# Row folds of a contextual-attention stage: last tile folded out of place, strip copies on one engine

**Trace summary.** How to read it: one execution, slowest core, us unless ns; L and a number is a source line. 1 busy time by engine, 2 the same in 40 slices (tenths; PEclk the granted TensorE clock), 3 DMA queues, 4 the chain that set the end, 5 groups by cost and what they waited for, 6 DMA issues and landing times. The chain is left out here.

```text
span 3394.5 us, 60487 instructions
## 1 busy us (share of the span) xinstructions
PE 3046.7 (90%) x25663; PEld 1390.5 (41%) x25663; DVE 2620.3 (77%) x2633; ACT 2433.2 (72%) x2978; POOL 232.5 (7%) x323
## 2 busy tenths in 40 slices
PE   5789999996978999997878999999688999999678
PEld 4543333334834333333744333333473433333355
DVE  4847998996657989988574899899675798989823
ACT  3329999994418999996424999998541899999520
POOL 1000000000000000000000000000000000000000
PEclk9899999996989999998788999999699999999879
DMA  0004565551002555553000555554100356555389
GB/s 29 0 1 110 122 128 116 126 122 63 1 0 63 116 127 122 127 117 102 14 0 12 114 126 122 119 128 104 63 1 0 75 116 127 121 121 127 87 294 365
DMA packets 66032, 325.12 MB, mean 96 GB/s; under 512 B 15488, under 2 KB 15904, under 8 KB 34512
## 3 DMA queue, kind: packets, MB, share of 16 engines
q0 software_dynamic: 36608, 251.67, 33.4%
q1 hardware_dynamic: 27984, 60.97, 5.3%
q10 hardware_dynamic: 1152, 8.39, 0.6%
HBM read 64.69 MB, written 21.43 MB: 25 GB/s over the span
## 5 line engine op out<-in xcount | busy, mean ns | idle before, releaser
L1255 DVE TENSOR_TENSOR S<-S,ring 128x2048 f32<-128x2048 f32 x736 | 1686.8, 2292 | 200.7 <-ACT ring L1234 153.5
L1234 ACT ACTIVATE ring<-ps 128x1536 f32<-128x1536 f32 x1024 | 1483.6, 1449 | 0.0
L1167 PE MATMUL ps<-ring,V 128*32 128x512 f32 x8192 | 1083.6, 605 | 11.3 <-DVE inverse_over_qlo L1263 11.3
L1232 ACT ACTIVATE ring<-ps 128x512 f32<-128x512 f32 x1024 | 613.7, 599 | 63.8 <-PE ps L1156 61.5
L1156 PEld LDWEIGHTS ps<-qhi,khi 32*128 32x128 f32 x4096 | 196.7, 182 | 873.8 <-ACT ring L1232 821.8
L1156 PE MATMUL ps<-qhi,khi 32*128 32x512 f32 x4096 | 520.3, 497 | 20.4 <-ACT ring L1232 12.6
L1156 PE MATMUL ps<-qlo,khi 32*128 32x512 f32 x4096 | 415.9, 393 | 0.0
L1156 PE MATMUL ps<-qhi,klo 32*128 32x512 f32 x4096 | 414.2, 393 | 0.0
L1167 PEld LDWEIGHTS ps<-ring,V 128*32 128x32 f32 x8192 | 165.7, 108 | 398.9 <-issue 361.5
L1141 POOL DMA_DIRECT2D M<-ring x192 | 161.4, 841 | 1447.5 <-ACT ring L1234 762.6
L832 PE MATMUL ps<-C,XT 128*128 128x512 f32 x512 | 220.8, 593 | 5.8 <-DVE C L748 5.8
(11 more groups left out here) (254 smaller groups left out, 2473.9 us busy)
## 6 DMA issues: line engine op xcount, KB each, us to landing
M<-ring POOLq DMA_DIRECT2D x224, 1024.0 KB, 7.3
W<-in_L_ffn_weight_dram POOLq DMA_DIRECT2D x16, 1024.0 KB, 10.4
W<-in_L_ffn_weight_dram SPq DMA_DIRECT2D x16, 1024.0 KB, 15.6
X<-in_x_dram SPq DMA_DIRECT2D x20, 512.0 KB, 5.3
t_scratch<-X SPq DMA_DIRECT2D x4, 2048.0 KB, 8.5
inverse_over_qlo<-zi_scratch SPq DMA_DIRECT2D x112, 64.0 KB, 4.6
tin<-t_scratch SPq DMA_DIRECT2D x3, 2048.0 KB, 12.4
out_dram<-tin ACTq DMA_DIRECT2D x6, 1024.0 KB, 7.0
```

The source lines that it names most:

```text
L1167: last = nc.tensor.matmul(ps[h * D:(h + 1) * D, 7, :], V[:, kt, h * D:(h + 1) * D], PR[:, t % PBUFS, h * BANK:(h + 1) * BANK], start=(kt = ...
L1232: nc.scalar.activation(PR[:, t % PBUFS, 0:BANK], ps[:, 0, :], ACT.Exp, scale=SCALE1).then_inc(sem("exp_done"), 1)
L1234: nc.scalar.activation(PR[:, t % PBUFS, BANK:H * BANK], ps[:, s:s + 3, :].rearrange("p a n -> p (a n)"), ACT.Exp, scale=SCALE1).then_inc(s ...
L1255: nc.vector.tensor_tensor(dst, dst, PR[:, t % PBUFS, :], ALU.add).then_inc(sem("tile_added"), 1)
```

**Old kernel.**

| | before |
|---|---|
| median of 3 runs | 3405.64 us (3403.35 to 3407.68) |
| the profiled execution: time, span | 3396.33 us, 3394.5 us |
| mean granted TensorE clock | 0.939 |
| PE busy | 3046.7 us, 90% |
| DVE busy | 2620.3 us, 77% |
| ACT busy | 2433.2 us, 72% |
| POOL busy | 232.5 us, 7% |

**Task.**

```python
def forward(X, mask):                      # X: group-normed image
    deconv_W = extract_patches(X, 4, 2, 1)       # 4x4 patches, stride 2
    Xd = X[:, :, ::2, ::2]                       # 32 x 32 positions
    conv_W = extract_patches(Xd, 3, 1, 1)
    ...
    scores = jnp.einsum('bpcuv,blcuv->blp', Xp, Wn).reshape(B, L, h, w)
    yi = scores * mm
    yi = jax.nn.softmax(yi * SCALE, axis=1) * mm
    T = jnp.einsum('blij,blcuv->bcijuv', yi, deconv_W)
    canvas = canvas.at[:, :, r[:, None, :, None], c[None, :, None, :]].add(T)
    return canvas[:, :, 1:1 + H, 1:1 + W] / 4.0
...
x = x + _L0_conv_ref(_gn(x), L0_conv_mask)
t = t + _L1_attn_ref(_ln_t(t), ...)              # self-attention, 4 heads, 4096 tokens
t = t + _L1_ffn_ref(_ln_t(t), ...)               # 64 experts, top 8 tokens each
```

**Patch.** The fold of row tile 7 (`LT - 1`) writes to `last_rows`, two bands in the memory of `kept`, in place of `C[i]`, and the products of that tile read the bands. ScalarE makes the three strip copies of `C[1]` as well as those of `C[0]`. VectorE waits for the copies and for the cleared first strip only ahead of the fold of tile 0, and the semaphore `unfolded_used` is gone.

```diff
--- before.py
+++ after.py
@@ -108,7 +108,7 @@
                   "key_ready", "key_high", "key_split", "value_ready", "value_out", "turned_sel", "kept_sel",
                   "pooled_done", "pooled_kept", "columns_folded", "exps_turned", "exps_normed", "gram_kept",
                   "mask_ready", "mask_turned", "mask_kept", "moved_on", "parity_ready", "pasted", "rows_folded", "scores_ready", "scores_scaled",
-                  "shifted_ready", "source_kept", "source_turned", "turned_out", "unfolded_used", "added",
+                  "shifted_ready", "source_kept", "source_turned", "turned_out", "added",
                   "bias_in", "canvas_added", "channel_stats", "first_done", "gelu_done",
                   "group_stats", "heads_normed", "lanes_ready", "logits_ready", "norms_ready", "norms_rooted",
                   "out_stored", "outputs_ready", "outputs_turned", "margins", "parts_ready", "projected", "projection_added",
@@ -641,6 +641,8 @@
         xs = C[1][:].rearrange("p r a c -> p (r a c)")[:, 0:4 * (LT + 1) * P].rearrange("p (a i n) -> p a i n", a=2, i=2)
 
         kept = xg[:].rearrange("p r c -> p (r c)")
+        band = (PAD - 1) * LOW
+        last_rows = [kept[:, i * band:(i + 1) * band].rearrange("p (r c) -> p r c", c=LOW) for i in range(2)]
         kept_at = [0]
         for l in range(LT - 1):
             kept_at.append(kept_at[-1] + (LT - 1 - l) * P)
@@ -735,17 +737,16 @@
 
                 dve.wait_ge(sem("columns_folded"), 2 * LT)
                 dve.wait_ge(sem("consts"), 3)
-                for q in range(ROWS - 1):
-                    nc.vector.tensor_copy(nextq[1][(q + 1) * LOW:(q + 2) * LOW], C[1][q * LOW:(q + 1) * LOW, 0:PAD - 1, LT - 1, :]).then_inc(sem("moved_on"), 1)
-                dve.wait_ge(sem("moved_on"), 2 * (ROWS - 1))
-                dve.wait_ge(sem("consts"), 5)
-                dve.wait_ge(sem("unfolded_used"), 1)
                 for t in range(LT - 1, -1, -1):
+                    if t == 0:
+                        dve.wait_ge(sem("moved_on"), 2 * (ROWS - 1))
+                        dve.wait_ge(sem("consts"), 5)
                     for i in range(2):
                         if t < LT - 1:
                             dve.wait_ge(sem("rows_folded"), 2 * (LT - 1 - t) + i - 1)
                         above = C[i][:, 0:PAD - 1, t - 1, :] if t else nextq[i][:]
-                        nc.vector.tensor_tensor(C[i][:, 1:PAD, t, :], C[i][:, 1:PAD, t, :], above, ALU.add).then_inc(sem("rows_folded"), 1)
+                        into = C[i][:, 1:PAD, t, :] if t < LT - 1 else last_rows[i]
+                        nc.vector.tensor_tensor(into, C[i][:, 1:PAD, t, :], above, ALU.add).then_inc(sem("rows_folded"), 1)
 
                 for i in range(2):
                     for a in range(2):
@@ -822,14 +823,13 @@
                 pe.wait_ge(sem("columns_folded"), 2 * LT)
                 for i in range(2):
                     for n in range(2):
-                        last = nc.tensor.matmul(ps[:, 4 + 2 * i + n, :], XT[:, 1, i, LT, :], C[i][:, 16 * n + 1:16 * n + 17, LT - 1, :], start=True, stop=False)
-                last.then_inc(sem("unfolded_used"), 1)
+                        nc.tensor.matmul(ps[:, 4 + 2 * i + n, :], XT[:, 1, i, LT, :], C[i][:, 16 * n + 1:16 * n + 17, LT - 1, :], start=True, stop=False)
                 for t in range(LT - 1, -1, -1):
                     for i in range(2):
                         pe.wait_ge(sem("rows_folded"), 2 * (LT - 1 - t) + i + 1)
                         for a in range(2):
                             for n in range(2):
-                                last = nc.tensor.matmul(ps[:, 4 * a + 2 * i + n, :], XT[:, a, i, t, :], C[i][:, 16 * n + 1 + a:16 * n + 17 + a, t, :],
+                                last = nc.tensor.matmul(ps[:, 4 * a + 2 * i + n, :], XT[:, a, i, t, :], (C[i][:, 16 * n + 1 + a:16 * n + 17 + a, t, :] if t < LT - 1 else last_rows[i][:, 16 * n + a:16 * n + 16 + a, :]),
                                                         start=(a == 0 and t == LT - 1), stop=(t == 0))
                                 if t == 0:
                                     last.then_inc(sem("pasted"), 1)
@@ -889,9 +889,10 @@
 
                 act.wait_ge(sem("columns_folded"), 2 * LT)
                 act.wait_ge(sem("consts"), 3)
-                for q in range(ROWS - 1):
-                    nc.scalar.activation(nextq[0][(q + 1) * LOW:(q + 2) * LOW], C[0][q * LOW:(q + 1) * LOW, 0:PAD - 1, LT - 1, :],
-                                         ACT.Copy).then_inc(sem("moved_on"), 1)
+                for i in range(2):
+                    for q in range(ROWS - 1):
+                        nc.scalar.activation(nextq[i][(q + 1) * LOW:(q + 2) * LOW], C[i][q * LOW:(q + 1) * LOW, 0:PAD - 1, LT - 1, :],
+                                             ACT.Copy).then_inc(sem("moved_on"), 1)
 
 
 def bound_logits(nc, sem, chain_of, ps, ones, wq, wk, bq, bk, bounded, kept_bytes):
```

**Outcome.** The edit hardly moved the run time (-0.23%).

| | before | after |
|---|---|---|
| median of 16 runs each | 3403.64 us (3392.23 to 3408.71) | 3393.78 us (3391.38 to 3399.74) |
| ratio, 95% interval | | 0.9977 (0.9969 to 0.9986) |
| profiled execution: time, span | 3396.33, 3394.5 us | 3392.37, 3390.6 us |
| mean granted TensorE clock | 0.939 | 0.937 |

The kernel became faster by 0.23%, 7.8 us by the ratio; the medians themselves lie 9.9 us apart. The runs of before spread over 16 us, those of after over 8 us.

What follows compares the result with a forecast made beforehand. TensorE was taken to bound the contextual stage's closing part, with VectorE's additions waiting for its products; starting folded products 1.61 us sooner an image saves 6.4 us in all, giving 3399.2 us, range 3396.0 to 3403.5.

Steps and rivals of the forecast that it cites:

- The mechanism inside the stage: Closing part of the contextual stage: the first row fold's wait leaves TensorE idle 1.45 us an image, 5.8 us over four.
- The folds stayed ahead of the products: First fold ends near 153.1, about four microseconds before TensorE wants it; folds 1.18 us apart each feed 3.4 us of work.
- the six copies: ScalarE's strip copies in the contextual stage: 1.10 us each, 6.6 us in all, ending near 158.5.
- the fold of tile 0 was not held up by them: ScalarE's copies end near 158.5, long before the fold of row tile 0, which would start near 168.3.
- the strip copies give nothing by themselves: VectorE's three copies, 3.79 us, already lay under the unfolded products, so moving them gains nothing by itself.
- The feared cost: Unbroken work delays TensorE's clock rise by 8 passes an image: 13.7 us more, kernel 3412.9 us; no row makes it likely.
- 1.61 us an image times four: First folded pass could start at 157.27 in place of 158.88, after the last unfolded one: 6.4 us in all, 0.19%.
- the stage's later work and the barrier behind it move forward unchanged: After the folded products start sooner in the contextual stage, everything later shifts with them, keeping the 1.61 us an image.

Runs made afterwards that it cites:

- the padded kernel: The kernel before plus one unused VectorE addition of about 0.6 us per image in the routing, ahead of its closing copy: 3395.63 us, ratio 0.9984.

**Why the prediction was wrong.**

The forecast was 3399.2 us (3396.0 to 3403.5), 6.4 us less than before; the measured median is 3393.8 us, at a ratio of 0.9977, 7.8 us less. That the two savings lie near each other is luck: the measured one comes in the main from something that the forecast did not have.

**What held.** The mechanism inside the stage came as forecast. TensorE's idle stretch of 1.45 us an image between the unfolded and the folded products is gone; the first folded pass followed the unfolded ones 0.43 us after the start of the last one. The folds stayed ahead of the products, the six copies took 6.61 us where 6.6 had been worked out, and the fold of tile 0 was not held up by them. That the strip copies give nothing by themselves inside the stage was right too: with three of them back on VectorE the kernel took 3394.1 us. The feared cost, a later rise of the clock under unbroken work, did not come.

**The step that failed: 1.61 us an image times four, with "the stage's later work and the barrier behind it move forward unchanged".** The time saved in the stage is not what the kernel gained. With only the wait for the unfolded products put back in the changed kernel, the idle stretch is there again and the stage is 1.7 us longer an image, 6.9 us in four, and the kernel took 3394.9 and 3395.0 us on two chips, ratios of 0.9982 and 0.9985 to the kernel before. Beside the 0.9977 of the full change that leaves 1.7 and 2.7 us for the stretch, and the intervals overlap. With five products more ahead of the unfolded ones, the same wait made the stage 6.9 us longer in all and the kernel 2.4 us by the ratios. The trace shows where the saving goes: with the wait, self-attention (from VectorE's first to its last addition into `S`) has a granted clock of 1.00 in the 10 us around its first addition and takes 495.7 us; without it, the clock fell to its low level just ahead of self-attention in every image, the same 10 us have 0.71, and it takes 497.5 us. So this is a low phase that the ordinary image of the kernel before does not have there, and it takes back what the stage saved: an ordinary pass of the loop, from one image's first unfolded product to the next one's, took 798.3 to 798.5 us before (797.2 or 797.3 just ahead of a late image, of which below) and 798.3 to 798.9 us after. Both kernels have a stretch ahead of self-attention in which TensorE is busy for only about half the time (3.1 of 6 us without the wait, 2.9 of 6 us with it); why the clock fell behind it in the one and not in the other was not isolated.

**The main cause of the measured gain** is that the change takes the loop out of a pattern in which images reach the unfolded products too early for the rise of TensorE's clock. In an ordinary image the eight passes of these products took 5.4 to 5.7 us; in such a *late* one (the clock rises late in it) they took 6.3 to 6.5 us, self-attention's first addition came 2.9 us later, and self-attention, at a granted clock of 0.67 in place of 1.00 at its start, took 2.2 us longer. All three profiles taken of the old timing (two of the kernel before, one with the out-of-place fold alone, which took the time of before, ratio 0.9999) show a pass of the loop of 797.2 to 797.4 us and then a late image, which costs a pass of about 802 us or, as the last image, 615.3 to 615.4 us up to the last addition of self-attention instead of 610.2 to 611.0. Every kernel that gained held its passes at 798.3 to 799.2 us once under way, and had no late image but the first. The strongest number: the kernel before with 0.6 us of useless addition in the routing of every image (the block behind self-attention), and nothing else changed, took 3395.6 us where the kernel before took 3400.1, ratio 0.9984 (0.9974 to 0.9993), with no late image after the first. By adding up it should have been 2.4 us slower. One late image, the first, was left in its profile, which took 3397.9 us; half of its ten executions took 3390.4 to 3393.7 us. So the gain can be had without any saving in the stage, and each of three small shifts gives most of it: longer routing, the wait gone, or the three copies on ScalarE with the wait kept (the bands alone gave 0.9999). The last is off the path in the stage, and self-attention is 0.6 us longer with it (495.7 against 495.1 us at full clock), about the padding's size. That this is how it works was not tested by itself.

The Trainium skill, page "TensorE: Matmul & The Clock Gate", Part 1, calls what gates the clock free-running: "it doesn't reset when your kernel starts". By that rule the rise is not tied to the kernel's own work and can fall in different places from one execution to the next. The traces agree, and show it from one image to the next as well: the unfolded passes of the kernel before took 5.47, 5.70, 6.46 and 6.47 us in one execution and 5.44, 5.55, 5.65 and 6.37 us in another.

**What was missing from the range.** Two levels had been taken as fixed that were not. The kernel before had three times behind it, 3403.35 to 3407.68 us, and a profile of 3396.33 us; its 16 runs then spread from 3392.23 to 3408.71 with a median 2 us lower, which is 2.0 of the 5.4 us by which the forecast missed. A profiled execution 9 us under the median was a sign that the loop has more than one length. The profile also had it: page and rows were read for image 1, whereas the unfolded passes of images 3 and 4 took a microsecond longer.

**Not every delay helps.** With one fold more between the unfolded products and the first row fold, 1.2 us an image, the kernel before took 3408.7 us, ratio 1.0024. Behind the longer idle stretch the granted clock fell to 0.50 for 3 us of folded products in two of four images, and the other two began self-attention at a clock of 0.69, without being late: the passes of the loop took 800 to 804 us.

**What stays open.** The three profiles of the old timing have 2.6 to 6.4 us more in the loop than the kernel after, which covers a part of the 7.8 us; no execution near the upper end of before's runs was profiled. The one nearest to the median of before's runs, the out-of-place fold alone at 3403.2 us, is 10.8 us longer than the profile after: 6.4 us in the loop and 4.2 us in the tail behind the last self-attention. That tail was 231.8 to 232.3 us in the three kernels without the wait and 229.6 to 236.0 us in the eight profiles with it; what it adds to the gain is not settled. How often an image comes late was seen in one execution of each kernel only; that it sets the medians is inferred from passes and times going together, and from the padded kernel. The mean granted clock points the same way: over 74 executions of the kernel before on three chips, those at 0.939 took 3394.9 to 3398.3 us and those at 0.936 took 3404.0 to 3408.7 us.

**What to carry to other kernels.**

In a loop whose passes each contain low and high phases of TensorE's clock, a microsecond saved in one stage need not shorten the pass, and a microsecond added elsewhere may. Before a saving of some 0.2% is believed or credited to its mechanism, compare the same instructions in every pass of the loop, read the length of each pass and the granted clock in the stage behind, and run one control that adds the same time somewhere harmless: if that gains as well, the saving need not be the cause. A profiled execution far from the median of its own kernel says that one trace is not enough.

**What the runs showed of the hardware.**

- Work added to a serial place made a kernel faster: 0.6 us an image, ratio 0.9984 (0.9974 to 0.9993).
- An idle stretch of TensorE of 1.45 us inside dense products left the granted clock at 1.00; with 1.2 us more it fell to 0.50 for some 3 us in two images of four, the two in which it had also risen late.
- With the stage 1.7 us shorter, and also with it 1.2 us longer, the granted clock in the 10 us around the first addition of self-attention was about 0.7; with the timing in between it was 1.00 in every image that was not late.
- Three instructions more on ScalarE in one stage, with three fewer on VectorE, made self-attention, whose program is the same, about 0.6 us longer (495.7 against 495.1 us): some 0.3 us at each of two places, 61 and 312 us behind its first addition. Near the first, ScalarE's idle time of 0.23 to 0.25 us marked "issue" stands before another activation than it does with VectorE's copies. That points to the instruction stream; what fetches or orders it was not tried.
